# Attention scores from 54 rows in half of TensorE's array, second pass in pairs

### Which function is being tuned?

```python
x = L0_attn_hidden_states
x = x + _layernorm(_L0_attn_ref(_layernorm(x), ...))
x = x + _layernorm(_L0_ffn_ref(_layernorm(x), ...))
x = x + _layernorm(_L1_attn_ref(_layernorm(x), L1_attn_Wqkv, L1_attn_Wo))
x = x + _layernorm(_L1_ffn_ref(_layernorm(x), ...))

def _L1_attn_ref(hidden_states, Wqkv, Wo):     # nH = 32, d = 16, S = 1024
    ...
    qkv = hidden_states @ Wqkv
    q = qkv[..., :nH * d].reshape(B, S, nH, d)
    k = qkv[..., nH * d:nH * d + d]
    v = qkv[..., nH * d + d:]
    scores = jnp.einsum('bqhd,bkd->bhqk', q, k) * scale
    ...
    alibi = slopes[:, None, None] * (pos_k - pos_q).astype(jnp.float32)
    causal = pos_k <= pos_q
    scores = jnp.where(causal[None, None], scores + alibi[None], NEG_INF)
    probs = jax.nn.softmax(scores, axis=-1)
    attn = jnp.einsum('bhqk,bkd->bqhd', probs, v).reshape(B, S, H)
    return attn @ Wo
```

### What does the change do?

The high part, the low part, the bias and the high part again of one head now take 54 rows (16 + 16 + 6 + 16), and the two heads of a pair lie in the two halves of the partitions, from row 0 and from row 64. The keys are held once per half instead of once per head in full height. A first-pass product takes one half; a second-pass product does too, and two of them, one for each half, are issued together at the second and fourth place of a slot, into two banks, with the mask products of a diagonal pair behind both. The first pass keeps its order, one product after another on three banks. The copies into the queries' rows are cut by half (six transfers per chunk instead of three, with half the rows each), ScalarE fills the keys in one instruction instead of two, and the order of heads in the weights follows.

```diff
-PD = 2 * D1
-LOW, HIGH2, BIAS_AT = 32, 64, 96
-STK = BIAS_AT + D1
+LOW, BIAS_AT, HIGH2 = D1, 2 * D1, 2 * D1 + BIAS_ROWS
+STK = HIGH2 + D1
+HROW = 64
+V_AT, V_FIRST = STK, HROW - STK
 SPAN = S // 2
 CHUNKS = HID // P
-CHUNK_ROWS = PAIRS * SPAN * D1 // P
+BIAS_PART = PAIRS * BIAS_ROWS
...
-        kt = at("kt", c_at, 74, [STK, 2, S], F32R)
+        kt = at("kt", c_at, 74, [HROW + STK, S], F32R)
...
             def queries_in(n):
 
-                f, rest = n % CHUNKS, (pairs(n), span(n // CHUNKS))
+                f = n % CHUNKS
+
+                def copy(at_row, p, staged):
+                    r = slice(HROW * p + at_row, HROW * p + at_row + D1)
+                    sp.dma_start(f32(qt[r, pairs(n), span(n // CHUNKS)]), f32(staged[HROW * p:HROW * (p + 1)]))\
+                      .then_inc(q_in[f], 16)
+
                 if n >= CHUNKS:
-                    sp.wait_ge(q_in[f], 48)
+                    sp.wait_ge(q_in[f], 96)
                 sp.wait_ge(q_hi_ready, n + 1)
-                sp.dma_start(f32(qt[(slice(0, PD), *rest)]), f32(q_high_of(n))).then_inc(q_in[f], 16)
-                sp.dma_start(f32(qt[(slice(HIGH2, HIGH2 + PD), *rest)]), f32(q_high_of(n))).then_inc(q_in[f], 16)
+                for at_row in (0, HIGH2):
+                    for p in range(2):
+                        copy(at_row, p, q_high_of(n))
                 sp.wait_ge(q_low_ready, n + 1)
-                sp.dma_start(f32(qt[(slice(LOW, LOW + PD), *rest)]), f32(q_low_of(n))).then_inc(q_in[f], 16)
+                for p in range(2):
+                    copy(LOW, p, q_low_of(n))
...
-                r = slice(HIGH2, HIGH2 + PD)
                 for p in range(2):
-                    ins = dve.scalar_tensor_tensor(kt[r, p, span(h)], KVP[h][r, :], kpick[r, p:p + 1],
-                                                   f32(kt[r, p, span(h)]), ALU.mult, ALU.subtract)
...
-                    to = attn.rearrange("p (g i q d) -> p i g q d", g=4, i=4, q=2)[:, :, :, q, :]
+                    w = HID // 2
+                    to = attn[:, q * w:(q + 1) * w].rearrange("p (i g d) -> p i g d", i=4, g=4)
...
-                    ins = act.activation(kt[r, p, span(h)], KVP[h][r, :], ACT.Copy, scale=kpick[r, p:p + 1])
-                ins.then_inc(k_hi_ready, 1)
+                r = slice(0, HROW + STK)
+                act.activation(kt[:, span(h)], KVP[h][r, :], ACT.Copy, scale=kpick[r, :]).then_inc(k_hi_ready, 1)
...
-            def s1_item(t, n):
+            def turn_shifts(t):
+                use = s1_use[t, len(pieces[t])]
+                pe.wait_ge(s1_read, use - S1_BUFS + 1)
+                pe.wait_ge(shift_ready, t + 1)
+                pe.transpose(s1_bank(use)[0:4 * PAIRS, 0:P], shift[:, t % 2].rearrange("p q s j -> p (q s j)"), ident[:])\
+                  .then_inc(s1_done, 1)
+
+            def s1_piece(t, n):
                 use = s1_use[t, n]
-                dst = s1_bank(use)
                 if use >= S1_BUFS:
                     pe.wait_ge(s1_read, use - S1_BUFS + 1)
                 if (t, n) == (HALF, 0):
-                    pe.wait_ge(qrow_in, 32)
-                    pe.wait_ge(kt_in, 32)
+                    pe.wait_ge(qrow_in, 64)
+                    pe.wait_ge(kt_in, 64)
                     pe.wait_ge(k_ready, 2)
                     for f in range(CHUNKS):
-                        pe.wait_ge(q_in[f], 96)
-                if n == len(pieces[t]):
-                    pe.wait_ge(shift_ready, t + 1)
-                    pe.transpose(dst[0:4 * PAIRS, 0:P], shift[:, t % 2].rearrange("p q s j -> p (q s j)"), ident[:])\
-                      .then_inc(s1_done, 1)
-                    return
-                q, j, nh, k0, kw, part = pieces[t][n]
+                        pe.wait_ge(q_in[f], 192)
+                p, j, nh, k0, kw, part = pieces[t][n]
+                r = slice(HROW * p, HROW * p + STK)
                 diagonal = k0 + kw == (t + 1) * P and not masked_on_dve(t, n)
                 for i in range(nh):
-                    ins = pe.matmul(dst[:, i * kw:(i + 1) * kw], qt[0:STK, j + i, cols(t)], kt[:, q, k0:k0 + kw],
+                    ins = pe.matmul(s1_bank(use)[:, i * kw:(i + 1) * kw], qt[r, j + i, cols(t)], kt[r, k0:k0 + kw],
                                     start=(i == 0), stop=not diagonal, skip_group_check=True)
                 if diagonal:
-                    ins = pe.matmul(dst[:, 0:nh * kw].rearrange("p (h k) -> p h k", h=nh)[:, :, kw - P:kw],
+                    ins = pe.matmul(s1_bank(use)[:, 0:nh * kw].rearrange("p (h k) -> p h k", h=nh)[:, :, kw - P:kw],
                                     masks[:, 0, :], masks[:, 1, :].unsqueeze(1).broadcast_to([P, nh, P]),
                                     start=False, stop=True, skip_group_check=True)
                 ins.then_inc(s1_done, 1)
+
+            def s1_items(items):
+                for t, n in items:
+                    if n == len(pieces[t]):
+                        turn_shifts(t)
+                    else:
+                        s1_piece(t, n)
...
-            def s2_piece(use, t, kb, p, g):
-                dst = s2_bank(use)
-                if use < last_use + S2_BUFS:
-                    if use >= S2_BUFS:
-                        pe.wait_ge(p_ready, use - S2_BUFS + 1)
-                elif use < last_use + len(S2_LAST):
-                    pe.wait_ge(s1_read, len(s1_order))
-                else:
-                    pe.wait_ge(p_ready, use - len(S2_LAST) + 1)
+            def s2_pair(first, t, kb, p, g):
+
+
+                for use in (first, first + 1):
+                    if use < last_use + S2_BUFS:
+                        if use >= S2_BUFS:
+                            pe.wait_ge(p_ready, use - S2_BUFS + 1)
+                    elif use < last_use + len(S2_LAST):
+                        pe.wait_ge(s1_read, len(s1_order))
+                    else:
+                        pe.wait_ge(p_ready, use - len(S2_LAST) + 1)
                 diagonal = kb == t
-                ins = pe.matmul(dst, kt[:, p, cols(kb)], qt[0:STK, 4 * g:4 * g + 4, cols(t)],
-                                start=True, stop=not diagonal, skip_group_check=True)
+                j = PAIRS // 2 * p + 2 * g
+                for half in range(2):
+                    r = slice(HROW * half, HROW * half + STK)
+                    ins = pe.matmul(s2_bank(first + half), kt[r, cols(kb)], qt[r, j:j + 4, cols(t)],
+                                    start=True, stop=not diagonal, skip_group_check=True)
+                    if not diagonal:
+                        ins.then_inc(s2_done, 1)
                 if diagonal:
-                    ins = pe.matmul(dst, masks[:, 0, :], masks[:, 2, :].unsqueeze(1).broadcast_to([P, 4, P]),
-                                    start=False, stop=True, skip_group_check=True)
-                ins.then_inc(s2_done, 1)
+                    for half in range(2):
+                        pe.matmul(s2_bank(first + half), masks[:, 0, :], masks[:, 2, :].unsqueeze(1).broadcast_to([P, 4, P]),
+                                  start=False, stop=True, skip_group_check=True).then_inc(s2_done, 1)
...
-                    if t is not None:
-                        s2_piece(4 * batch + g, t, kb, p, g)
-                    for item in after[g]:
-                        s1_item(*item)
+                    if t is not None and g % 2:
+                        s2_pair(4 * batch + g - 1, t, kb, p, g - 1)
+                    s1_items(after[g])
...
-    q_cols = wqkv[:, :, :HID].reshape(KC, P, CHUNKS, 4, PD).transpose(0, 1, 2, 4, 3).reshape(KC, P, HID)
+    q_cols = wqkv[:, :, :HID].reshape(KC, P, CHUNKS, 4, 2, D1).transpose(0, 1, 2, 4, 5, 3).reshape(KC, P, HID)
     k_cols, v_cols = wqkv[:, :, HID:HID + D1], wqkv[:, :, HID + D1:]
+    kv_cols = []
+    for v_part in (v_cols[:, :, :V_FIRST], np.pad(v_cols[:, :, V_FIRST:], ((0, 0), (0, 0), (0, 2 * V_FIRST - D1)))):
+        kv_cols += [k_cols, k_cols, k_cols[:, :, :BIAS_ROWS], k_cols, v_part]
+    at_head = np.arange(H1).reshape(2, 2, 4, 2).transpose(0, 2, 1, 3).reshape(H1)
+    wo1 = i["L1_attn_Wo"].reshape(H1, D1, HID)[at_head].reshape(HID, HID)
```

More of the change, by code:

```diff
@@ L90, in constants @@
     q_bias = np.stack([one * s_hi, a_hi, a_lo, one * s_lo, b_hi, b_lo], -1)
[L91 to L94, removed]
+    q_rows = q_bias.reshape(2, SPAN, PAIRS, 2, BIAS_ROWS).transpose(0, 3, 4, 2, 1)
+    rows = q_rows.reshape(4, BIAS_PART, SPAN).transpose(1, 0, 2)
+    k_rows = np.stack([pos, one[:, 0], one[:, 0], pos, one[:, 0], one[:, 0]])
+    k_pick = np.zeros((P, 1), np.float32)
     for p in range(2):
[L96 to L101, removed]
+        for start in (0, LOW, HIGH2):
+            k_pick[HROW * p + start:HROW * p + start + D1] = 1
     w0 = w0.reshape(NT, P, PAIRS, 2).transpose(1, 0, 3, 2)
@@ L109, in constants @@
         "c_rows": rows,
-        "c_krows": k_rows.reshape(2 * D1, 2, SPAN),
+        "c_krows": k_rows.reshape(BIAS_ROWS, 2, SPAN),
         "c_kpick": k_pick,
@@ L198, in attention_slots @@
```

(85 more changed lines are left out.)

### Where does the old version spend its time?

The page is one execution under the profiler, slowest core; times in us unless marked ns, Lnnn a source line. Parts: engine busy times, 40 slices in busy tenths (PEclk is TensorE's granted clock), DMA queues, the critical chain, the costliest instruction groups (busy, mean ns, idle before and its releaser), DMA issues.

```text
span 776.2 us, 9718 instructions
## 1 busy us (share of the span) xinstructions
PE 743.3 (96%) x3570; PEld 515.6 (66%) x3570; DVE 454.8 (59%) x1017; ACT 360.7 (46%) x606; POOL 264.2 (34%) x215
## 2 busy tenths in 40 slices
PE   6999997999999999999998899999999999999996
PEld 4568886888888788788776445655545454343884
DVE  5778775421112326411766988787887887234685
ACT  3545555433333533332420455555565666787122
POOL 2755556663367664342502101012000203021233
PEclk9999999999999999999998999999999999999999
DMA  8911001342223223210790680001000000000011
GB/s 330 368 55 69 1 1 41 114 178 96 108 82 100 100 85 102 102 42 0 122 147 12 86 122 3 1 2 53 3 1 1 2 1 1 15 0 1 1 55 54
DMA packets 15988, 51.55 MB, mean 66 GB/s; under 512 B 2435, under 2 KB 3331, under 8 KB 14534
## 3 DMA queue, kind: packets, MB, share of 16 engines
q1 hardware_dynamic: 15942, 50.95, 23.3%
HBM read 41.11 MB, written 2.10 MB: 56 GB/s over the span
## 4 chain that ended last, share of the span: by engine, by line
PE 71%; DVE 8%; DMA 2%; ACT 1%; POOL 1%; issue 1%; SPq 0%; POOLq 0%; DVEq 0%
PE psum L1574 8%; PE psum L1488 8%; PE psum L1586 7%; PE psum L1328 7%; PE psum L1359 7%; PE psum L1361 7%; PE psum L1360 7%; PE psum L1330 6%; PE psum L1329 6%; PE psum L1333 3%; DVE rowmax L800 3%; DVE psum L796 2%; PE psum L1577 2%; DMA qt<-shift_t 2%; PE psum L1497 1%; PE psum L1499 1%
## 5 line engine op out<-in xcount | busy, mean ns | idle before, releaser
L1149 ACT ACTIVATE probs<-psum 128x512 f32<-128x512 f32 x288 | 161.0, 603 | 92.8 <-PE psum L1574 60.1
L1168 POOL TENSOR_TENSOR rstd<-ve,mhalf 128x1 f32<-128x1 f32 x64 | 36.9, 577 | 331.0 <-DVE ve L622 322.3
L1488 PE MATMUL psum<-kt,qt 112*128 112x512 f32 (+3 forms) x384 | 131.0, 398 | 4.6 <-DVE rowmax L800 3.3
L800 DVE TENSOR_REDUCE rowmax<-psum 128x1 f32<-128x512 f32 (+2 forms) x176 | 113.2, 685 | 20.2 <-PE psum L1488 11.0
L1203 POOL TENSOR_TENSOR wf_lo<-wf_raw,wf_hi 128x1536 fp32r<-128x1536 f32 x28 | 98.1, 3503 | 74.4 <-ACT wf_hi L942 74.3
L1574 PE MATMUL psum<-qt,kt 112*128 112x512 f32 x288 | 120.5, 440 | 1.8 <-DMA qt<-shift_t 1.3
L1574 PEld LDWEIGHTS psum<-qt,kt 112*128 112x128 f32 x288 | 53.5, 190 | 61.9 <-ACT probs L1149 49.9
L694 DVE TENSOR_TENSOR hid<-silu,psum 128x512 f32<-128x512 f32 x28 | 19.2, 687 | 127.4 <-PE psum L1361 116.4
L1488 PEld LDWEIGHTS psum<-kt,qt 112*128 112x128 f32 x384 | 70.3, 194 | 30.7 <-DVE rowmax L796 9.9
L796 DVE CUSTOM_DVE_ANT_0 psum<-psum,late 128x512 f32<-128x512 f32 (+1 forms) x128 | 77.6, 647 | 19.5 <-PE psum L1488 18.5
L1359 PE MATMUL psum<-mt_hi,wf_hi 128*128 128x512 f32 x224 | 87.7, 391 | 0.3 <-PE psum L1330 0.3
(11 more groups left out here) (158 smaller groups left out, 1305.1 us busy)
## 6 DMA issues: line engine op xcount, KB each, us to landing
wf_raw<-in_wf SPq DMA_DIRECT2D x28, 768.0 KB, 4.3
wo_raw<-in_wo SPq DMA_DIRECT2D x9, 1024.0 KB, 11.3
x<-in_x SPq DMA_DIRECT2D x8, 256.0 KB, 9.6
wq_raw<-in_wq SPq DMA_DIRECT2D x8, 256.0 KB, 4.7
qt<-qh SPq DMA_DIRECT2D x8, 256.0 KB, 10.6
qt<-mt_hi SPq DMA_DIRECT2D x8, 256.0 KB, 11.9
out<-x SPq DMA_DIRECT2D x8, 256.0 KB, 2.0
we_raw<-in_we SPq DMA_DIRECT2D x4, 382.0 KB, 7.7
```

What stands on the lines that cost most here:

```text
L800: dve.tensor_reduce(rowmax[:, b, part, q, j:j + nh], s1_bank(use)[:, 0:nh * kw].rearrange("p (h k) -> p h k", h=nh), X, ALU.max)\
L1149: act.activation(probs[:, use % P_BUFS, :], s2_bank(use), ACT.Exp).then_inc(p_ready, 1)
L1488: ins = pe.matmul(dst[:, i * kw:(i + 1) * kw], qt[0:STK, j + i, cols(t)], kt[:, q, k0:k0 + kw], start=(i == 0), stop=not diagonal, skip_gr ...
```

### How fast was the old version?

| | |
|---|---|
| time, median of three runs (lowest to highest) | 779.24 us (778.08 to 780.28) |
| profiled execution, its own time | 778.07 us |
| span in the trace | 776.2 us |
| TensorE busy | 743.3 us, 96% |
| VectorE busy | 454.8 us, 59% |
| ScalarE busy | 360.7 us, 46% |
| GpSimd busy | 264.2 us, 34% |
| TensorE's share of the chain that ended last | 71% |

### Faster or slower?

New time over old: 1.042, so slower.

The changed kernel takes 812.33 us, median of four runs (811.99 to 812.55), beside 778.77 us before: ratio 1.042, 95% interval 1.0394 to 1.0446. It is slower by 33.5 us. The forecast was 768 us with a range of 751 to 786.

What follows compares the result with a forecast made beforehand. TensorE was taken to bound the kernel, busy 59.62 of 60 us between 560 and 620 us. Terms: 33 - 13 - 6 - 7 + 4 = 11 us saved, so 768 us, range 751 to 786.

Steps and rivals of the forecast that it cites:

- the 33 us that the forecast took for this: Second pass: the two 54-row products of a pair overlap, saving one 0.23 us product in each of 144 pairs, 33 us.
- strongest way to the slower side: Second pass: second weight load waits for the first product, no overlap, switches stay; 795 us; slower in all had 0.21.
- this saving lies nearly all on the path: Whole kernel: nearly all of the net 11 us saved was expected to shorten the kernel's time.
- the wait for a second bank and VectorE together: Second pass: pairs need two free banks of three, and VectorE above 90% busy delays maxima banks; together 7 us lost.
- Changes of shape: Switches between half-array and whole-array products: about 0.1 us on the way out and as much on the way in.
- 13 us for turns and projections: About 64 turns and output projections use the whole array and need switches at 0.2 us each, 13 us lost.
- the lost gain of 6 us: Mask products at the 32 diagonal pairs use the whole array; each pair loses its 0.2 us of gain, 6 us.
- The 4 us that neighbouring maxima products in opposite halves were to give back: First pass: neighbouring maxima products in opposite halves overlap, giving perhaps 4 us back.
- The key rows were held to be harmless since their bytes stay: Query and key transfers: they keep their bytes; no time was put in the sum for them.

### Why was the prediction wrong?

The forecast was 11 us faster, and the kernel is 33.5 us slower. The main cause is the half-array shape of the score products, through the changes of shape around it and through the lower clock that came with it. In the kernel before, with nothing changed but the rows of these products, 66 rows (just over half of the array) took 785.5 us and 64 rows (half of it) 847.2 us, one run each. Where both ran at full clock, from the first output of tile 2 to the last output, 66 rows took 236.7 us, as before the change, and 64 rows 266.4. In the changed kernel, where pairs overlap, 33.5 us stay.

- That the two products of a pair run side by side was right. In 126 of 144 pairs the second starts less than 0.01 us after the first. Of the 33 us that the forecast took for this, 21 were seen: from the second tile's first output on, 268 second-pass products account for 60.7 us of TensorE's order instead of 81.6. The forecast's strongest way to the slower side, pairs that do not overlap, named the right side by the wrong mechanism.
- That this saving lies nearly all on the path was wrong. With mask products cut to 64 rows, so that they need no change of shape, the second pass of tiles 4 and 5 and half of 6 took 116.0 us with pairs and 115.7 us with the same products issued singly, 117.2 before the change, while TensorE's busy time was 105.4, 109.3 and 116.6 us. With pairs TensorE idled there for 6.4 us in front of second-pass products until ScalarE's exponentials freed a bank, and for 2.4 us until VectorE's maxima did. The forecast put the wait for a second bank and VectorE together at 7 us of 33; here they took nearly all of what the pairs save over single products. VectorE is busy for 83% of the stretch in all three and ScalarE for about 60%, so neither is full. Which of them sets the pace, or whether the three banks of each pass do, was not tested.
- Changes of shape were named, and the masks mis-sized. The forecast took 13 us for turns and projections, about what was seen: 10 us more behind them from the second tile's first output on. For the masks it took only the lost gain of 6 us, and left out the first pass's 48 mask products; in the same part of the kernel TensorE spends 15 us more behind mask products. Taking the masks of both passes to 64 rows shortened the kernel by about 20 us at the same mean granted clock (823.3 to 825.2 us against 803.5 to 805.3), of which at most 7 by overlap within pairs. A mask product between two score products took 0.69 us for the three in one shape and 1.18 us with three changes of shape, 0.16 us per change, not 0.1. The Trainium skill, "TensorEngine Tiling (Array Packing)", section Tiling Modes, says that changing the tiling mode drains TensorE; the trace fits that with these 0.16 us per change, but does not show the drain itself.
- The 4 us that neighbouring maxima products in opposite halves were to give back did not show. Neighbours do overlap: 49 of them start within 0.06 us of the one before, where none did before the change. Still TensorE spends 79.9 us instead of 73.6 from these products to the next start, waits and changes of shape behind them included.
- The clock was not in the sum at all. Between 390 and 760 us TensorE was at half clock for 54.6 us instead of 10.2. One microsecond at half clock came with 0.23 us of time in one pair of runs and 0.45 us in another, so these 44 us cost 10 to 20, an estimate. How much it can matter shows with the 64-row masks: that kernel is still 24 us over the kernel before, all of it before 558 us, where it is at half clock for 78.5 us; from there to the last output it takes 185.0 us and the kernel before 184.6. The profile before had the warning: its clock was at half from 414 to 421 and from 431 to 435 us, where the work is short products with masks and waits.
- The key rows were held to be harmless since their bytes stay. Their place in the queue moved behind two chunks of queries, and TensorE stood for 4.84 us. With them sent earlier, that wait was gone, and the fastest run, at the changed kernel's mean clock, was 3.9 us faster; the other three ran at lower clocks and were slower. That this wait brings the clock down was my first theory; without the wait the clock fell at the same point (400.8 us, and 400.2 in the changed kernel), and the theory fell.

What stays open is what exactly brings the clock down. With 66 rows instead of 112, and nothing else changed, the time at half clock rose from 10 to 37.5 us; with 64 rows and the changes of shape to 88.7; and with 64-row masks in the changed kernel, which take away the changes at the masks, it was 78.5 us, beside 81.9 with whole-array masks of the same data. So the changes at the masks are not needed for it. That fewer rows contribute rests on one run, and these 27 us are no more than the time at half clock differed between two runs of the same instructions (54.6 and 81.9 us in the changed kernel and in its copy with zeros as mask data). How much is due to rows and how much to the remaining changes of shape was not separated. The Trainium skill, "TensorE: Matmul & The Clock Gate", section Part 1, says that "the default state is throttled, and activity releases the throttle." The trace bears out the two levels. It does not show the release by activity as its records tell it: with 64 rows they cover all of 440 to 480 us, at a granted clock of 0.50; but the ends of these records are modelled, so pauses of the array within them are not excluded.

### What carries over to other kernels?

Before packing products into half of the array, list what else uses the array between them: every mask, turn or projection in another shape is two changes, here about 0.16 us each, and the products that stayed just above the half (66 rows) paid none. Then look at the engines that take the results, and at the banks: here, with VectorE busy for 83% of a stretch and three banks for each pass, TensorE's saving turned into waits. And read the granted clock by stretch, not as a mean of the span: this stage had two dips before the change, and lost an estimated 10 to 20 us by its clock where 11 were to be gained.

### What was not expected of the hardware?

- Two rows of a product, 66 or 64, made 62 us of 785 in the kernel before, 30 of them at full clock.
- TensorE ran at half clock for 40 us on end while its records left no gap (64 rows, 440 to 480 us). The clock was half in fact: neighbours of 512 columns in one shape started 0.43 us apart there, and 0.23 at full clock.
- The granted clock of one and the same kernel varied from run to run: 0.920 to 0.961 with the key rows early (808 to 833 us), where the kernel before had 0.985 to 0.991 in all runs.
